# A mixture-of-experts layer behind a graph aggregation: six node parts instead of five

## The edit

The parts have 24, 22, 20, 14, 12 and 8 node tiles; the steps at which they are routed, scattered and sent through the experts follow. No other line changes. `slot_tiles` is then 56, 52, 48, 36, 32, 24 (248) instead of 56, 52, 48, 44, 40 (240). The fifth part is scattered from step 102 on; the last part of eight tiles takes four places between the combinations.

```diff
-ROUTED_AT = [31, 53, 73, 91, 107]
-SCATTERED_AT = [34, 56, 76, 94]
-EXPERTS_AT = [42, 64, 83, 101, 116]
+ROUTED_AT = [31, 53, 73, 87, 99, 107]
+SCATTERED_AT = [34, 56, 76, 90, 102]
+EXPERTS_AT = [42, 64, 83, 99, 111, 122]
 STREAMED_TO = 108
 MOVES_FROM, MOVE_SLOTS, COMBINED_FIRST = 104, 9, 11
 DRAIN = 40
 ROWS16 = 112
-PART_TILES = [24, 22, 20, 18, 16]
+PART_TILES = [24, 22, 20, 14, 12, 8]
```

## What the kernel has to compute

```python
edge_index = jnp.stack([src, dst])
xn = _layernorm(x, axis=-1)
x = x + _L0_gnn_ref(xn, ..., edge_index) + _L0_mix_ref(xn[None], ...)[0]
x = x + _L0_ffn_ref(_layernorm(x, axis=-1)[None], ...)[0]
...
def _L0_ffn_ref(x, Wg, bg, W1, b1, W2, b2):
    gate_scores = x @ Wg + bg
    _, idx = jax.lax.top_k(gate_scores, K)                       # K = 2 of E = 8
    mask = jax.nn.one_hot(idx, E, dtype=x.dtype).sum(axis=-2)
    h = jax.nn.gelu(jnp.einsum('td,edh->teh', xf, W1) + b1[None], approximate=False)
    y = jnp.einsum('teh,ehd->ted', h, W2) + b2[None]
    out = jnp.einsum('ted,te->td', y, mf)
```

## Where the time went without the edit

| | |
|---|---|
| median of three runs | 5,299.28 us (5,293.9 to 5,303.74) |
| the profiled execution | 5,303.89 us, its span 5,302.2 us |
| mean granted TensorE clock | 0.743 |
| TensorE matmul busy | 3,710.0 us (70%) |
| GpSimd busy | 3,814.1 us (72%) |
| VectorE busy | 1,866.0 us (35%) |
| ScalarE busy | 1,458.5 us (28%) |
| chain that ended last | GpSimd 32%, issue 10%, TensorE 7% |

### One profiled run, no edit

The page is one execution under the profiler, slowest core; times in us unless marked ns, Lnnn a source line. Parts: engine busy times, 40 slices in busy tenths (PEclk is TensorE's granted clock), DMA queues, the critical chain, the costliest instruction groups (busy, mean ns, idle before and its releaser), DMA issues.

```text
span 5302.2 us, 67838 instructions
## 1 busy us (share of the span) xinstructions
PE 3710.0 (70%) x20512; PEld 3200.1 (60%) x20512; DVE 1866.0 (35%) x5406; ACT 1458.5 (28%) x3646; POOL 3814.1 (72%) x4456
## 2 busy tenths in 40 slices
PE   5767787666666666665677764588668768877883
PEld 4656776555555555554556543387658767766773
DVE  7542232444444444442444321123112312312343
ACT  2251111222222222221222100044224324424231
POOL 2147777777777777776777777777777777776677
PEclk8858888666666666666676655599869878878997
DMA  3153333333323232323233223366546646656676
GB/s 91 45 154 101 109 102 91 86 87 87 88 86 90 85 90 84 90 86 104 81 87 94 83 73 92 111 184 191 168 124 193 189 142 184 195 147 192 173 198 171
DMA packets 490706, 639.91 MB, mean 121 GB/s; under 512 B 130760, under 2 KB 400431, under 8 KB 489999
## 3 DMA queue, kind: packets, MB, share of 16 engines
q1 hardware_dynamic: 332684, 365.92, 23.0%
q0 software_dynamic: 157696, 269.98, 18.7%
HBM read 470.37 MB, written 164.69 MB: 120 GB/s over the span
## 4 chain that ended last, share of the span: by engine, by line
POOL 32%; issue 10%; PE 7%; DMA 1%; DVE 1%; ACT 1%; SPq 0%; DVEq 0%; POOLq 0%; ACTq 0%
POOL gathered_rows L711 26%; POOL expert_in_rows L1727 4%; PE bank L1851 3%; PE bank L1836 3%; POOL onehot L1996 1%; ACT aggT L1887 0%; DMA gathered_rows<-g_table,idx 0%; PE bank L730 0%; POOL held L706 0%; DVE aggT L1921 0%; SPq L85 0%; DMA work<-xm_rows 0%; ACT L1887 0%; PE bank L1867 0%; DMA onehot<-expert_out_rows,slots 0%
## 5 line engine op out<-in xcount | busy, mean ns | idle before, releaser
L711 POOL DMA_INDIRECT gathered_rows<-g_table,idx x3328 | 3169.0, 952 | 982.1 <-issue 959.3
L730 PE MATMUL bank<-onehot,gathered_rows 128*128 128x80 f32 x6656 | 1573.0, 346 | 1235.6 <-DMA gathered_rows<-g_table,idx 1210.8
L730 PEld LDWEIGHTS bank<-onehot,gathered_rows 128*128 128x128 f32 x6656 | 1268.7, 245 | 1591.9 <-DMA gathered_rows<-g_table,idx 1047.1
L775 DVE TENSOR_TENSOR aggT<-aggT,bank 128x80 f32 x416 | 98.9, 238 | 1207.6 <-PE bank L730 1190.5
L1836 PE MATMUL bank<-nodes,aggT 128*125 x1920 | 484.0, 396 | 19.7 <-DVE aggT L1921 15.6
L1836 PEld LDWEIGHTS bank<-nodes,aggT 128*125 128x125 f32 x1920 | 357.2, 197 | 73.3 <-issue 27.8
L1887 ACT ACTIVATE aggT<-bank,work 128x125 f32<-128x125 f32 x960 | 271.5, 369 | 370.1 <-PE bank L1851 368.3
L752 DVE TENSOR_TENSOR onehot<-bank,dstT 128x1280 f32<-128x1280 f32 x208 | 308.4, 1483 | 0.4 <-issue 0.4
L1851 PE MATMUL bank<-work,aggT 128*128 128x125 f32 x1920 | 275.9, 304 | 46.0 <-ACT aggT L1887 44.6
L1851 PE MATMUL bank<-work,nodes 128*128 128x125 f32 x1920 | 279.4, 307 | 36.6 <-ACT aggT L1887 36.6
L1851 PEld LDWEIGHTS bank<-work,aggT 128*128 128x128 f32 x1920 | 264.3, 218 | 53.5 <-issue 50.5
(11 more groups left out here) (195 smaller groups left out, 4865.9 us busy)
## 6 DMA issues: line engine op xcount, KB each, us to landing
gathered_rows<-g_table,idx POOLq DMA_INDIRECT x3328, 2.5
aggT<-in_ffn_W SPq DMA_DIRECT2D x97, 512.0 KB
nodes<-in_ffn_W SPq DMA_DIRECT2D x88, 512.0 KB
expert_in_rows<-zeros SPq DMA_DIRECT2D x120, 250.0 KB
work<-expert_in_rows SPq DMA_DIRECT2D x120, 224.0 KB
expert_out_rows<-aggT SPq DMA_DIRECT2D x120, 224.0 KB
xnT_tiles<-gathered_rows SPq DMA_DIRECT2D x100, 125.0 KB, 2.1
more<-xnT_tiles SPq DMA_DIRECT2D x100, 125.0 KB
```

Of the source, the lines that this page charges most:

```text
L711: nc.gpsimd.indirect_dma_start(self.rows[:, k, :], None, table, bass.IndirectOffsetOnAxis(ap=idx[par][:, e:e + 1], axis=0)).then_inc(got[k ...
L730: mm = nc.tensor.matmul(window[w][:, 0:SPAN], self.rows[:, k, :], onehot[par][:, e, :], start=(e % WIN == 0), stop=(e % WIN == WIN - 1))
```

## Expected

GpSimd was taken to bound the second aggregation, TensorE the drain and GpSimd's fetches the tail. Scatters +12, experts +9 and tail -32 us sum to -11 us: 5,288 us, range 5,270 to 5,306 us.

## Timing with the edit

Change in run time: -0.32%.

| | before | six parts |
|---|---|---|
| median of eight runs | 5,303.57 us | 5,284.30 us (5,281.21 to 5,287.68) |
| ratio to before | | 0.9968, 95% interval 0.9957 to 0.9978 |
| span of the profiled execution | 5,302.2 us | 5,279.8 us |
| mean granted TensorE clock | 0.743 | 0.742 |

The kernel became 0.32% faster, 17 us by the ratio. The forecast was 5,288 us, worked out from 5,299.28 us, the median of the first three runs; the median of eight is 5,303.57 us.

What follows compares the result with a forecast made beforehand.

Steps and rivals of the forecast that it cites:

- 13 places left before and 7.8 after: Tail: combination places still to come when the experts end; 5.2 fewer at 6.1 us a pair, 32 us saved.
- the 1.2 places: Combination list: experts end at step 130.0 instead of 129.3, when 46.2 places instead of 45 have passed.
- the last part's fetches: Tail: they stand about four places behind the last expert tile, so they should not wait for it.
- The step that missed: Scatters: two more pairs before step 104 (44 instead of 42), eight transfers at 1.49 us, drain starts 12 us later.
- the predicted -11: Sum of the three terms in us: scatters +12, experts +9, tail -32.
- The expert tiles: Drain from step 104: 77 tiles instead of 75 follow, 2 x 4.46 = 9 us more.
- Routing: Second aggregation: routing should cost nothing where it moves, since GpSimd stays the limit there.
- the strongest way to a slower kernel: Steps 99 to 104: VectorE's routing chain stalls GpSimd for its full length, some 25 us, giving 5,313 us.
- the prediction's price of about 1.5 us for every indirect transfer: Second aggregation, bounded by GpSimd: every indirect transfer costs about 1.5 us with its issue time.

## Afterwards

### Why the prediction was right in direction and 6 us short of the gain

**The main cause of the 17 us is four fewer places in the schedule of the combination.** Its moves (one fetched pair of node tiles each) stand every nine slots of a list that every engine runs in order; as long as the experts run, the moves can't overtake it. What is left of the list when the last expert tile ends is fetched then, at 6.1 us a pair. The last part's scatter takes one place per pair, so a last part of 8 tiles instead of 16 frees four. The prediction counted 13 places left before and 7.8 after, 32 us less; measured, the stretch behind the last expert tile fell from 79.2 to 47.1 us, 32.1 us less. GpSimd's fetch transfers (four to a pair) from that tile on, in the kernel before and with six parts:

```profile
L1996 POOL DMA_INDIRECT onehot<-expert_out_rows,slots x47: 1184/1199/1679, 5221.9 to 5293.5; - x47
L1996 POOL DMA_INDIRECT onehot<-expert_out_rows,slots x25: 1184/1199/1657, 5233.2 to 5271.2; - x25
```

They are 5.5 pairs fewer, where 5.2 were counted. Both counts are over a pair too high in themselves (47 transfers are 11.8 pairs, 25 are 6.3), and either stretch ends with some 9 us from the start of the last transfer to the end of the kernel, which the prediction hadn't; the two errors cancel in each kernel, and in the difference they drop out. With the four places put back, empty, and everything else as changed, the kernel took 5,310.93 us instead of 5,284.30, and that stretch was 73.4 us: 26.3 of the 32.1 us are the four places. The other 5.8 us fit the 1.2 places (7 us) that the prediction had for experts which end later in the list. The prediction also said that the last part's fetches would not have to wait for its experts; behind the last expert tile GpSimd waited for none.

**What the smaller last part is for.** By itself, on the old grid, it is worth nothing, as the same run shows. But the four places can't be had as cheaply without it, for two reasons. With the five parts kept and four places taken out by putting moves between the last part's scatters, the kernel took 5,297.57 us, a ratio of 0.9988. First, the last expert tile came 16.3 us later after the last gather than in the kernel before; with two more expert tiles to do, the six parts took only 8.6 us more there. Second, the tail fell to 61.1 us and not to 47.1: all eight pairs of a last part of 16 tiles follow the last expert tile, after a wait of 6.0 us for its stored rows, where a last part of 8 tiles leaves four. With the five parts and the scatters packed into half the slots the kernel took 5,302.76 us, with the same tail (61.3 us) and the last expert tile 24.0 us later after the last gather. The prediction read the four places as a matter of counting; it didn't say that they need this room.

**The step that missed: the scatters before the last gather.** The steps with gathers end with step 103. The prediction said that two more pairs of scatters fall before step 104, 12 us. The stretch up to the last gather grew by 5.6 us, one pair at 1.49 us a transfer. The fourth pair of the fifth part stands in step 103 at slot 15, and there the gather is issued first and the scatter behind it. The six-part kernel's scatter transfers around the last gather (which began at 4,851.3 us), by stretches:

```profile
4836.00:4843.00 7.00, 4.77 (x4) 1.00 0.63 188
4843.00:4852.00 9.00, 0.00 (x0) 0.72 0.76 183
4852.00:4860.00 8.00, 4.77 (x4) 0.68 0.76 148
```

One pair ends before the last eight gathers, the next comes after them, when it delays nothing that waits for gathered rows. This one term is 6.4 of the 6.9 us between the predicted -11 and the -17.9 us of the stretches. Its mechanism held: with three pairs of scatters moved behind the last gather, that gather came 18.5 us earlier and the kernel took 5,270.89 us. That the forecast time, 5,288 us, is only 4 us from 5,284.30 is luck in part: it started from a median of 5,299.28 us that was 4.3 us low, and from the median of eight, 5,303.57 us, the same -11 us would have given 5,293 us.

**The expert tiles** were sized right: 77 tiles instead of 75 from step 104 on, forecast 9 us; the stretch from the last gather to the last expert tile grew by 8.6 us.

**Routing** (VectorE's work that gives a part's nodes their experts) was said to cost nothing where it moves, and the strongest way to a slower kernel was that the packed steps 99 to 104, with expert tiles, a routing and a scatter together, would stall GpSimd for some 25 us. Nothing of the kind shows. Gathers of the six-part kernel in three stretches of 50 us:

```profile
4700.00:4750.00 50.00, 37.72 (x40) 0.93 0.66 193
4750.00:4800.00 50.00, 37.97 (x40) 0.90 0.65 184
4800.00:4850.00 50.00, 23.84 (x26) 0.87 0.69 188
```

Forty gathers in 50 us are one every 1.25 us, and the stretch with 26 holds three pairs of scatters: 12 x 1.49 us is 18 us, the time of the 14 missing gathers. GpSimd was not held up in this time, which takes in the packed steps. It looks 76% busy there and is full, since each transfer of 0.94 us has 0.31 us of issue time behind it. So the prediction's price of about 1.5 us for every indirect transfer holds for scatters and fetches, and a gather costs 1.25 us; its sum used the price for scatters alone. The Trainium skill, page "Perfetto Trace Analysis", section "What "DMA-bound" means", names a second kind of DMA-bound kernel, one whose issuing engine shows solid transfers, which the page calls the generation of descriptors. The trace agrees in that one transfer follows the other, but with the 0.31 us between them the engine shows as 76% and not as solid.

### What to carry to other kernels

Where several engines run one static list, cut the time at the points where the limit changes (here the last gather and the last expert tile) and cost a change in each piece; the same GpSimd transfer was worth its full 1.49 us in the first piece and, by the run with three pairs moved, at most 0.6 us in the second (6.7 us for 12). In the drain count places of the list, not work: a place that is still to come when the slowest engine ends costs a full move. And before taking places out, look how much must follow the slowest engine's last result (eight pairs here with a last part of 16 tiles, 61 us of tail in both kernels with four places less), and whether the work packed closer shares an in-order queue with loads that the slow engine needs. The same page of the Trainium skill, section "Optimization Strategy", says that interleaving regimes with different limits may help; three pairs of scatters moved from one regime to the next agree with it, at 5,270.89 us against 5,284.30.

### What was not expected of the hardware

Nothing in the engines themselves. The surprise was the load queue: GpSimd's late scatters reached TensorE through SP. In the run with the packed scatters TensorE waited 13.9 us for expert rows whose loads stood behind others, and VectorE 11.1 us in one wait for a store of expert rows, which is in SP's list too. The start of the scatters differed by up to 7.5 us between the profiled executions (3,192.2 to 3,199.7 us), the three kernels with six parts at 3,192.2 to 3,195.2 and the three with five at 3,196.1 to 3,199.7; nothing tried here explains it.
